# Six of eight projections of an attention batch in two halves, two steps apart (rope and latent layers)

## Chip, cores and metric

The kernel runs on one core of a Trainium2 chip. The metric is the device time in microseconds (us) from a run's start to its end, as a median of runs; lower is better. PE is TensorE, DVE VectorE, ACT ScalarE, POOL GpSimd, SP the engine whose queue issues most DMAs.

## The reference

Eight sublayers, each with a layernorm before and a residual after: decay attention, experts, rope attention, experts, causal attention, experts, latent attention, experts. x is 8 batches of 512 tokens of 256 values. The change is in two of them, rope and latent attention, each with 16 heads of 16 values. Rope, cut down:

```python
qkv = (x @ Wqkv).reshape(b, l, 3, H, DH)
q, k, v = (qkv[:, :, 0], qkv[:, :, 1], qkv[:, :, 2])
q = q * cos + rotate_half(q) * sin
k = k * cos + rotate_half(k) * sin
scores = jnp.einsum('bqhd,bkhd->bhqk', q, k) * scale
attn = jax.nn.softmax(scores, axis=-1)
out = jnp.einsum('bhqk,bkhd->bqhd', attn, v)
out = out.reshape(b, l, d)
return out @ Wo
```

Latent attention is the same with q = x (no projection of q), k and v from two projections in a row (folded into one beforehand by the kernel), and biases.

## The kernel before

Both layers are built by one function, `mha_pairs`. A batch is worked off in 32 **steps**, u = 0 to 31. A step stands for one tile of scores: 128 keys of one pair of heads against 512 queries. At step u of batch b each engine has a fixed list, written out by hand:

- PE: the scores for the exponential (`exp_scores`, L2354), called **E(u)** below; the scores whose row maxima will be needed 16 steps later (`max_scores`, L2341), **T(u)**; on odd steps the value sums (`value_sums`, L2367), **V(u)**, eight matmul records in the trace, or four; and at the steps of the table `USES` a projection (`work`).
- ACT: the exponential of E(u) (L2476), **X(u)**; then the copy of the projection that PE made at step u - 1; after X(u) with u = 2, 10, 18, 26 a copy of four heads' value sums (`take_heads`).
- DVE: if an output projection (Wo0 or Wo1) was made at step u - 1, its sum with the residual and its statistics (`add_out`, L2585 to L2593); then the row maxima of T(u) (L2552), **M(u)**; at u = 0, 8, 16, 24 the splitting of maxima into two halves of float16, after u = 9 and 25 the reciprocal of totals; at the steps of `ROTATE_AT` the shuffle of a projected chunk of k or q (`rotate`, L2544).
- POOL: for each rotation a **chain** of five operations (L2135 to L2156) that makes the rotated chunk and its float16 parts, chains 0 to 3 for k0, q0, k1, q1; the normalising of a batch two ahead; the scaling of heads.
- SP: writes the parts to DRAM and loads them in another layout (`load_half`), half 0 for heads 0 to 7 and half 1 for heads 8 to 15; moves row maxima, heads and totals in the same manner. Its order is a fixed list, which the change leaves.

The scores lie in three places of PSUM in turn, in the order T(u), E(u+1), T(u+1) and so on. So E(u) waits for M(u-2), and T(u) for X(u-1). T(16) of batch b is the first to read half 0 of batch b+1, T(0) the first to read half 1 of the batch. All projections share one place of PSUM, `psM`: each waits until the one before was copied or added (`m_taken`).

The eight projections of a batch are k0, q0, v0, v1, k1, q1 (for the next batch; k0 is the first 128 columns of k) and Wo0, Wo1 (for the batch before). Each is four matmul records of 512 columns or eight of 256 in the trace. xT0 and xT1 are transposes of the normalised input of the batch two ahead. Latent has no q0 and q1; its chains 1 and 3 rotate xT instead.

Of the kernel before, what the change touches and what calls it, by code (L numbers as in the profile page):

```python
# [2000 lines left out]
def mha_pairs(nc, g, ins, project_q, biased, results):  # L2001
# [11 lines left out]
    USES = [(0, "k0"), (2, "q0"), (6, "v0"), (10, "v1"), (14, "k1"), (16, "q1"), (20, "Wo0"), (22, "Wo1"), (26, "xT0"),  # L2013
            (30, "xT1")]
    if not project_q:
        USES = [(u, name) for u, name in USES if name[0] != "q"]
    OF_BATCH = {"xT0": 2, "xT1": 2, "k0": 1, "q0": 1, "k1": 1, "q1": 1, "v0": 1, "v1": 1, "Wo0": -1,
# [4 lines left out]
    ROTATE_AT = [2, 4, 16, 18]  # L2022
    NORMALISE_AT, PV_AT = 6, 1
    INVERT_AT, SCALE_AT = (25, 9), (28, 12)

    def uses_at(b, u):

        return [(name, b + OF_BATCH[name]) for at, name in USES if at == u and 0 <= b + OF_BATCH[name] < NB]

# [14 lines left out]
    with ExitStack() as ctx:  # L2044
# [261 lines left out]
        def _(pe):  # L2306
            def work(name, nb):

                if turn[name, nb]:
                    pe.wait_ge(m_taken, turn[name, nb])  # L2310
# [5 lines left out]
                elif kind in "kq":  # L2316
                    w = wk if kind == "k" else wq
                    for c in range(2):
                        last = pe.matmul(psM[:, :], w[:, c, n * P:(n + 1) * P], xnT[:, c, :], start=(c == 0), stop=(c == 1))
                else:  # L2320
                    if kind == "Wo":
                        pe.wait_ge(heads_scaled, 2 * nb + 2)
                    src, w = (xnT, wv) if kind == "v" else (attnT, wo)
                    for t in range(2):
                        for c in range(2):
                            tok = (2 * n + t) * P
                            last = pe.matmul(psM[:, t * D:(t + 1) * D], src[:, c, tok:tok + P], w[:, c, :],
                                             start=(c == 0), stop=(c == 1))
                last.then_inc(m_ready, 1)
# [58 lines left out]
            for b in range(NB):  # L2388
                for u in range(STEPS):
# [3 lines left out]
                    if u % 2 == PV_AT:  # L2393
                        if u > PV_AT:
                            value_sums(b, u // 2 - 1)
                        elif b:
                            value_sums(b - 1, 15)
                    for name, nb in uses_at(b, u):
                        work(name, nb)
# [724 lines left out]
```

## Time and profile before

| | |
|---|---|
| time, median of 3 runs | 2896.77 us (2890.14 to 2900.31) |
| the profiled execution | 2895.65 us |
| its span, first to last instruction | 2893.9 us |
| PE busy | 2258.5 us (78%) |
| DVE busy | 1916.9 us (66%) |
| ACT busy | 1515.0 us (52%) |
| POOL busy | 953.3 us (33%) |
| TensorE's mean granted clock | 0.898 of 2.4 GHz |

Shares of the whole span say little, since eight sublayers have different limits. Rope's loop of eight batches lies from about 964 to 1415 us, latent's from 2145 to 2600 us. There the timelines of single engines and tables of stretches cut at a T(0) or T(16) are to be read.

### The profile page before, as it was taken

The numbers are of one execution on the slowest core, as the hardware profiler recorded it, in microseconds if no ns is written. First come the engines' busy times: TensorE is split into PE (matmuls) and PEld (weight loads), VectorE is DVE, ScalarE is ACT, GpSimd is POOL, SyncE is SP. The second block draws the span as 40 slices with busy tenths as digits, with TensorE's granted clock in tenths as the row PEclk, the third lists the DMA queues.
The fourth block names the chain that finished last, engine by engine and source line by source line (L and its number), as shares of the span: only waits on it lengthen the run. The fifth ranks groups of instructions, "written<-read, shape, count | busy, mean of one in ns | idle before, by whom it ended". The sixth has DMA issues, their size and how long they took to land. (4 is left out here: it accounts for less than half of the span.)

```text
span 2893.9 us, 40103 instructions
## 1 busy us (share of the span) xinstructions
PE 2258.5 (78%) x13166; PEld 1120.7 (39%) x13166; DVE 1916.9 (66%) x4453; ACT 1515.0 (52%) x2394; POOL 953.3 (33%) x883
## 2 busy tenths in 40 slices
PE   4799999998665788888567687399768888874698
PEld 2344444443543222222156455256422222213465
DVE  5788888886536888888362444578478888754343
ACT  2476666777523477767552333255237667662122
POOL 0332222330133346453023310445326456413111
PEclk7799999999887799999889799599869999995799
DMA  7556565560155133333216100455323323224242
GB/s 244 186 184 184 172 184 176 177 191 24 71 171 155 54 94 94 94 98 94 87 47 206 53 1 32 170 199 219 138 75 100 99 83 104 83 69 154 92 141 78
DMA packets 220385, 352.90 MB, mean 122 GB/s; under 512 B 39781, under 2 KB 165768, under 8 KB 215444
## 3 DMA queue, kind: packets, MB, share of 16 engines
q1 hardware_dynamic: 204644, 300.92, 33.4%
q0 software_dynamic: 15536, 49.41, 5.0%
q8 instruction: 108, 1.77, 0.3%
q14 instruction: 97, 0.79, 0.1%
HBM read 181.71 MB, written 168.89 MB: 121 GB/s over the span
## 5 line engine op out<-in xcount | busy, mean ns | idle before, releaser
L1816 DVE CUSTOM_DVE_ANT_0 decay_junk<-decay_scores_q,decay_corr 128x512 bf16<-128x512 f32 x512 | 338.5, 685 | 109.9 <-PE decay_scores_q L1553 108.2
L1733 ACT ACTIVATE decay_probs<-decay_scores_k 128x512 f32<-128x512 f32 x512 | 294.4, 597 | 189.3 <-PE decay_scores_k L1572 154.0
L2476 ACT ACTIVATE latent_probs<-latent_scores,latent_escale 128x1024 f32<-128x1024 f32 x256 | 280.0, 1114 | 154.8 <-PE latent_scores L2354 154.4
L2552 DVE TENSOR_REDUCE rope_mx<-rope_scores 128x2 f32<-128x1024 f32 x256 | 308.7, 1217 | 72.3 <-PE rope_scores L2341 69.6
L2476 ACT ACTIVATE rope_probs<-rope_scores,rope_escale 128x1024 f32<-128x1024 f32 x256 | 280.3, 1114 | 145.5 <-PE rope_scores L2354 145.1
L2552 DVE TENSOR_REDUCE latent_mx<-latent_scores 128x2 f32<-128x1024 f32 x256 | 307.3, 1217 | 71.6 <-PE latent_scores L2341 70.7
L1553 PE MATMUL decay_scores_q<-decay_KS,decay_QS 96*128 96x512 bf16 x512 | 204.4, 400 | 36.4 <-DVE decay_mx L1816 23.3
L1569 PE MATMUL decay_scores_k<-decay_QS,decay_KS 99*128 99x384 bf16 (+3 forms) x512 | 156.9, 307 | 14.8 <-DMA decay_QS<-decay_mT 7.0
L2367 PE MATMUL latent_out_heads<-latent_probs,latent_Vaug 128*32 128x512 f32 x1024 | 143.0, 631 | 6.3 <-ACT latent_Osb L2467 4.0
L2341 PE MATMUL latent_scores<-latent_KS,latent_QS 48*128 48x512 f16 x512 | 104.3, 406 | 54.2 <-ACT latent_probs L2476 38.1
L2367 PE MATMUL rope_out_heads<-rope_probs,rope_Vaug 128*32 128x512 f32 x1024 | 137.5, 609 | 6.4 <-ACT rope_Osb L2467 4.0
L2341 PE MATMUL rope_scores<-rope_KS,rope_QS 48*128 48x512 f16 x512 | 101.6, 395 | 51.9 <-ACT rope_probs L2476 38.8
L1597 PE MATMUL decay_out_heads<-decay_probs,decay_Vaug 128*32 128x512 f32 x1024 | 141.2, 624 | 0.8 <-DVE decay_probs L1828 0.8
L208 PE MATMUL experts_logits_results<-experts_we,experts_xT 128*128 x384 | 113.7, 424 | 14.4 <-ACT experts_xT L262 6.4
L2354 PE MATMUL latent_scores<-latent_QS,latent_KS 50*128 50x512 f16 x512 | 102.2, 400 | 23.7 <-DVE latent_mx L2552 23.2
L1569 PEld LDWEIGHTS decay_scores_k<-decay_QS,decay_KS 99*128 99x128 bf16 x512 | 49.4, 97 | 176.6 <-issue 87.1
L58 POOL DMA_INDIRECT dispatched<-experts_XN,experts_slot x64 | 62.7, 979 | 144.7 <-DVE experts_slot L337 100.0
L348 DVE TENSOR_TENSOR experts_y<-experts_logits_results,experts_be 128x256 f32<-128x256 f32 x96 | 39.7, 424 | 104.9 <-PE experts_logits_results L208 71.2
L2354 PE MATMUL rope_scores<-rope_QS,rope_KS 50*128 50x512 f16 x512 | 99.2, 388 | 8.9 <-DVE rope_mx L2552 8.7
L1572 PE MATMUL decay_scores_k<-decay_QS,decay_KS 99*128 99x256 bf16 (+2 forms) x384 | 104.8, 274 | 0.0
L765 ACT ACTIVATE experts4x_hT<-experts4x_inner 128x512 f16<-128x512 f32 x64 | 38.2, 597 | 125.5 <-PE experts4x_inner L669 125.5
L1828 DVE COPY_PREDICATED decay_probs<-decay_later,decay_scores_q 128x512 f32<-128x512 uint32 x128 | 93.2, 729 | 12.1 <-ACT decay_scores_q L1737 12.1
(445 smaller groups left out, 4979.2 us busy)
## 6 DMA issues: line engine op xcount, KB each, us to landing
decay_KS<-decay_parts_dram SPq DMA_DIRECT2D x64, 384.0 KB
decay_QS<-decay_parts_dram SPq DMA_DIRECT2D x64, 384.0 KB
decay_parts_dram<-decay_parts SPq DMA_DIRECT2D x56, 384.0 KB, 3.1
experts3x_w<-in_w_dram SPq DMA_DIRECT2D x16, 1024.0 KB, 11.3
weight_parts<-experts3x_w SPq DMA_DIRECT2D x8, 2048.0 KB, 7.6
experts4x_w<-weight_parts SPq DMA_DIRECT2D x8, 2048.0 KB, 8.1
decay_parts_dram<-decay_parts SPq DMA_DIRECT2D x56, 256.0 KB, 3.3
experts_xin<-dispatched SPq DMA_DIRECT2D x96, 128.0 KB
```

The source lines that it names most:

```text
L208: last = pe.matmul(psL[:, n % 2, 0:D], xT[:, n % 2, c, :], we[:, c, bass.ds(at, D)], start=(c == 0), stop=(c == 1))
L1553: pe.matmul(psA[:, A_BANK[k], :], QS[0:96, 0, c, hh, qt * P:(qt + 1) * P], KS[0:96, NV - 1, c, hh, :], start=True, stop=True).then_inc(a_r ...
L1569: last = pe.matmul(psB[:, s % 2, 0:end], KS[:, 1, c, hh, keys], QS[:, 0, c, hh, 0:end], start=True, stop=True)
L1572: last = pe.matmul(psB[:, s % 2, end:S], KS[:, 0, c, hh, keys], QS[:, 1, c, hh, end:S], start=True, stop=True)
L1597: last = pe.matmul(psO[32 * h:32 * h + 32, :], Vaug[:, b % 2, kt, 4 * grp + h, :], probs[:, (b * 16 + kk) % PSLOTS, h, :], start=(kt == 0) ...
L1733: act.activation(probs[:, (b * 16 + kk) % PSLOTS, h, :], psB[:, s % 2, :], ACT.Exp, scale=scale).then_inc(exp_done, 1)
L1816: dve.tensor_tensor_reduce(junk[:, a % 2, :], psA[:, A_BANK[k], :], corr[:, qt, :], 1.0, -3.0e38, ALU.mult, ALU.max, mx[:, grp % 2, qt, h: ...
L2341: last = pe.matmul(psS[:, slot_of("top", n), y, :], QS[rows, nb % 2, c, l, qt * P:(qt + 1) * P], KS[rows, nb % 2, c, l, :], start=True, st ...
L2354: last = pe.matmul(psS[:, slot_of("exp", b * STEPS + u), y, :], KS[rows, b % 2, c, l, kt * P:(kt + 1) * P], QS[rows, b % 2, c, l, :], star ...
L2367: last = pe.matmul(psO[32 * h:32 * h + 32, :], Vaug[:, b % 2, kt, 4 * grp + h, :], probs[:, kk % 2, h, :], start=(kt == 0), stop=(kt == 3))
L2476: act.activation(probs[:, kk % 2, 2 * (u % 2):2 * (u % 2) + 2, :], psS[:, slot_of("exp", n), :, :], ACT.Exp, scale=escale[:, 0:1]).then_in ...
L2552: dve.tensor_reduce(mx[:, grp % 2, :, hp, qt], psS[:, slot_of("top", n), :, :], AX.X, ALU.max).then_inc(a_done, 1)
```

## The change

The table of uses now names the step at which a projection is finished; a new table `BEGIN` names the step at which its first half is made. For q0, v0, v1, k1, Wo0 and Wo1 the first half is made two steps ahead of the second. For k and q a half is one of the two chunks of 128 values summed over; for v and Wo it is one of two tiles of 128 tokens. k0 and q1 stay whole. Copies on ACT and `add_out` on DVE stay whole and follow the second half. Rotations, normalising, one reciprocal and one scaling move to later steps with them. In latent, without q0 and q1, five projections of six are made in halves.

```diff
-    USES = [(0, "k0"), (2, "q0"), (6, "v0"), (10, "v1"), (14, "k1"), (16, "q1"), (20, "Wo0"), (22, "Wo1"), (26, "xT0"),
+    USES = [(0, "k0"), (4, "q0"), (8, "v0"), (12, "v1"), (16, "k1"), (18, "q1"), (22, "Wo0"), (26, "Wo1"), (28, "xT0"),
             (30, "xT1")]
+    BEGIN = {"q0": 2, "v0": 6, "v1": 10, "k1": 14, "Wo0": 20, "Wo1": 24}
...
-    ROTATE_AT = [2, 4, 16, 18]
-    NORMALISE_AT, PV_AT = 6, 1
-    INVERT_AT, SCALE_AT = (25, 9), (28, 12)
+    ROTATE_AT = [2, 6, 18, 20]
+    NORMALISE_AT, PV_AT = 8, 1
+    INVERT_AT, SCALE_AT = (26, 9), (30, 12)
...
-            def work(name, nb):
+            def work(name, nb, halves=(0, 1)):
 
-                if turn[name, nb]:
+                if turn[name, nb] and 0 in halves:
                     pe.wait_ge(m_taken, turn[name, nb])
...
-                    for c in range(2):
+                    for c in halves:
                         last = pe.matmul(psM[:, :], w[:, c, n * P:(n + 1) * P], xnT[:, c, :], start=(c == 0), stop=(c == 1))
                 else:
-                    if kind == "Wo":
+                    if kind == "Wo" and 0 in halves:
                         pe.wait_ge(heads_scaled, 2 * nb + 2)
...
-                    for t in range(2):
+                    for t in halves:
...
-                last.then_inc(m_ready, 1)
+                if 1 in halves:
+                    last.then_inc(m_ready, 1)
...
+                    for name, nb in begun_at(b, u):
+                        work(name, nb, (0,))
                     for name, nb in uses_at(b, u):
-                        work(name, nb)
+                        work(name, nb, (1,) if name in BEGIN else (0, 1))
```

PE in rope, batch 1, steps 6 to 8 before: `rope_work<-rope_wv,rope_xnT` is v0, `rope_out_heads` a V.

```order
L2327 MATMUL rope_work<-rope_wv,rope_xnT 128x256 x4
L2354 MATMUL rope_scores<-rope_QS,rope_KS 128x512 x2
L2341 MATMUL rope_scores<-rope_KS,rope_QS 128x512 x2
L2367 MATMUL rope_out_heads<-rope_probs,rope_Vaug 32x512 x4
L2354 MATMUL rope_scores<-rope_QS,rope_KS 128x512 x2
L2341 MATMUL rope_scores<-rope_KS,rope_QS 128x512 x2
L2354 MATMUL rope_scores<-rope_QS,rope_KS 128x512 x2
```

The same place now:

```order
L2333 MATMUL rope_work<-rope_wv,rope_xnT 128x256 x2
L2361 MATMUL rope_scores<-rope_QS,rope_KS 128x512 x2
L2348 MATMUL rope_scores<-rope_KS,rope_QS 128x512 x2
L2374 MATMUL rope_out_heads<-rope_probs,rope_Vaug 32x512 x4
L2361 MATMUL rope_scores<-rope_QS,rope_KS 128x512 x2
L2348 MATMUL rope_scores<-rope_KS,rope_QS 128x512 x2
L2333 MATMUL rope_work<-rope_wv,rope_xnT 128x256 x2
L2361 MATMUL rope_scores<-rope_QS,rope_KS 128x512 x2
```

Two of v0's four matmuls (one tile of tokens) moved from step 6 to step 8, between T(8) and E(9).

DVE in rope, batch 1, from the splitting of maxima at step 16 to the one at step 24, before. `rope_mx` is an M (x2: two in a row), `rope_sh` a rotation, `X<-X,rope_work` and the three rows behind it one `add_out`:

```order
L2568 STREAM_TRANSPOSE rope_mpT<-rope_mp 128x32
L2544 STREAM_SHUFFLE rope_sh<-rope_f 128x512
L2552 TENSOR_REDUCE rope_mx<-rope_scores 128x2 x2
L2544 STREAM_SHUFFLE rope_sh<-rope_f 128x512
L2552 TENSOR_REDUCE rope_mx<-rope_scores 128x2 x2
L2585 TENSOR_TENSOR X<-X,rope_work 128x2x256
L2588 BN_STATS rope_st<-X 128x6 x2
L2591 BN_AGGR rope_mv<-rope_st 128x2 x2
L2593 COPY X<-rope_mv 128x2x2
L2552 TENSOR_REDUCE rope_mx<-rope_scores 128x2 x2
L2585 TENSOR_TENSOR X<-X,rope_work 128x2x256
```

The same place now:

```order
L2577 STREAM_TRANSPOSE rope_mpT<-rope_mp 128x32
L2561 TENSOR_REDUCE rope_mx<-rope_scores 128x2 x2
L2553 STREAM_SHUFFLE rope_sh<-rope_f 128x512
L2561 TENSOR_REDUCE rope_mx<-rope_scores 128x2 x2
L2553 STREAM_SHUFFLE rope_sh<-rope_f 128x512
L2561 TENSOR_REDUCE rope_mx<-rope_scores 128x2 x2
L2594 TENSOR_TENSOR X<-X,rope_work 128x2x256
L2597 BN_STATS rope_st<-X 128x6 x2
L2600 BN_AGGR rope_mv<-rope_st 128x2 x2
L2602 COPY X<-rope_mv 128x2x2
L2561 TENSOR_REDUCE rope_mx<-rope_scores 128x2 x2
```

Both rotations moved two steps back, the first sum of output from step 21 to 23 and the second from 23 to 27. The order of POOL's and SP's instructions is the same before and now; only what they wait for comes at other times.

## Rows read from the trace of the kernel before

**Rows 1.** The page's costliest groups: busy us, mean ns | idle before, what ended it.

```profile
L2476 ACT ACTIVATE rope_probs<-rope_scores,rope_escale 128x1024 f32<-128x1024 f32 x256 | 280.3, 1114 | 145.5 <-PE rope_scores L2354 145.1
L2552 DVE TENSOR_REDUCE rope_mx<-rope_scores 128x2 f32<-128x1024 f32 x256 | 308.7, 1217 | 72.3 <-PE rope_scores L2341 69.6
```

**Rows 2.** PE's timeline, rope batch 3, steps 12 to 16: start, length, [idle before].

```profile
1158.29 0.39 PE L2354 MATMUL rope_scores<-rope_QS,rope_KS 50*128 50x512 f16 x2
...
1159.95 0.39 PE L2341 MATMUL rope_scores<-rope_KS,rope_QS 48*128 48x512 f16 x2 [0.84 <-ACT rope_probs L2476]
1160.27 1.07 PE L2367 MATMUL rope_out_heads<-rope_probs,rope_Vaug 128*32 128x512 f32 x8
1161.27 0.39 PE L2354 MATMUL rope_scores<-rope_QS,rope_KS 50*128 50x512 f16 x2
1161.50 0.38 PE L2341 MATMUL rope_scores<-rope_KS,rope_QS 48*128 48x512 f16 x2
1161.81 1.98 PE L2319 MATMUL rope_work<-rope_xnT,rope_wk 128*128 128x512 f32 x4
1163.72 0.39 PE L2354 MATMUL rope_scores<-rope_QS,rope_KS 50*128 50x512 f16 x2
...
1165.26 0.39 PE L2354 MATMUL rope_scores<-rope_QS,rope_KS 50*128 50x512 f16 x2
1166.75 0.39 PE L2341 MATMUL rope_scores<-rope_KS,rope_QS 48*128 48x512 f16 x2 [1.10 <-DMA rope_QS<-rope_parts_dram]
```

**Rows 3.** Stretches, cut at T(0) or T(16): length, busy (instructions) by engine, clock, DMA.

```profile
core 0: us, PE busy (x) PEld busy (x) DVE busy (x) ACT busy (x) POOL busy (x), PEclk, DMA share, GB/s
996.20:1021.50 25.30, 20.76 (x143) 5.26 (x142) 21.78 (x28) 19.83 (x22) 11.07 (x10) 1.00 0.36 101
1021.50:1366.10 344.60, 305.10 (x1866) 98.00 (x1864) 284.33 (x397) 243.14 (x262) 172.16 (x152) 1.00 0.33 95
1136.50:1166.80 30.30, 26.66 (x160) 8.44 (x156) 23.39 (x28) 21.89 (x24) 18.39 (x16) 1.00 0.32 91
1166.80:1194.40 27.60, 24.44 (x158) 8.03 (x158) 24.81 (x39) 18.81 (x21) 11.07 (x10) 1.00 0.34 97
2201.60:2549.20 347.60, 292.43 (x1820) 92.51 (x1816) 285.14 (x397) 238.58 (x250) 192.18 (x177) 0.96 0.33 94
2231.00:2260.90 29.90, 25.11 (x152) 8.14 (x154) 25.73 (x39) 18.70 (x20) 11.04 (x10) 0.89 0.32 90
2290.30:2316.90 26.60, 22.34 (x152) 7.37 (x154) 24.81 (x39) 18.62 (x20) 11.04 (x10) 1.00 0.34 100
```

**Rows 4.** POOL's timeline, rope batch 3: chain 0's first, chain 1's first and last.

```profile
1142.84 1.27 POOL L2135 TENSOR_TENSOR rope_fc<-rope_f,rope_tab 128x512 f32<-128x512 f32 x1 [4.09 <-DVE rope_sh L2544]
...
1148.62 1.27 POOL L2135 TENSOR_TENSOR rope_fc<-rope_f,rope_tab 128x512 f32<-128x512 f32 x1
...
1153.29 1.16 POOL L2156 TENSOR_TENSOR rope_parts<-rope_fc,rope_parts 128x512 f16<-128x512 f32 x1
```

**Rows 5.** SP's DMA queue, rope batch 3: row maxima written, then the four half loads.

```profile
1155.41 0.58 SPq L2218 DMA_DIRECT2D rope_tops_dram<-rope_mpT  x1
...
1159.88 0.82 SPq L2211 DMA_DIRECT2D rope_KS<-rope_parts_dram  x2
1160.75 0.89 SPq L2211 DMA_DIRECT2D rope_QS<-rope_parts_dram  x2
```

**Rows 6.** DVE's timeline, rope batch 3: a rotation; an addition between pairs of maxima.

```profile
1146.13 0.75 DVE L2544 STREAM_SHUFFLE rope_sh<-rope_f 128x512 f32<-128x512 f32 x1
...
1178.10 2.35 DVE L2552 TENSOR_REDUCE rope_mx<-rope_scores 128x2 f32<-128x1024 f32 x2
1180.37 0.68 DVE L2585 TENSOR_TENSOR X<-X,rope_work 128x512 f32<-128x512 f32 x1
...
1182.23 2.35 DVE L2552 TENSOR_REDUCE rope_mx<-rope_scores 128x2 f32<-128x1024 f32 x2
```

**Rows 7.** PE's timeline, latent batch 1: a wait for a maximum, then a Wo.

```profile
2235.02 0.39 PE L2354 MATMUL latent_scores<-latent_QS,latent_KS 50*128 50x512 f16 x2 [1.65 <-DVE latent_mx L2552]
...
2237.91 2.76 PE L2327 MATMUL latent_work<-latent_wo,latent_attnT 128*128 128x256 f32 x8
```

More of the change, by code:

```diff
@@ L2011, in mha_pairs @@
     KQ_TOP = 8.0 if project_q else 4.0 / Q_RAISE
-    USES = [(0, "k0"), (2, "q0"), (6, "v0"), (10, "v1"), (14, "k1"), (16, "q1"), (20, "Wo0"), (22, "Wo1"), (26, "xT0"),
+    USES = [(0, "k0"), (4, "q0"), (8, "v0"), (12, "v1"), (16, "k1"), (18, "q1"), (22, "Wo0"), (26, "Wo1"), (28, "xT0"),
             (30, "xT1")]
+    BEGIN = {"q0": 2, "v0": 6, "v1": 10, "k1": 14, "Wo0": 20, "Wo1": 24}
     if not project_q:
         USES = [(u, name) for u, name in USES if name[0] != "q"]
+        BEGIN = {name: u for name, u in BEGIN.items() if name[0] != "q"}
     OF_BATCH = {"xT0": 2, "xT1": 2, "k0": 1, "q0": 1, "k1": 1, "q1": 1, "v0": 1, "v1": 1, "Wo0": -1,
@@ L2021, in mha_pairs, with begun_at @@
     END_USES = [(n, NB - 1) for n in ("Wo0", "Wo1")]
-    ROTATE_AT = [2, 4, 16, 18]
-    NORMALISE_AT, PV_AT = 6, 1
-    INVERT_AT, SCALE_AT = (25, 9), (28, 12)
+    ROTATE_AT = [2, 6, 18, 20]
+    NORMALISE_AT, PV_AT = 8, 1
+    INVERT_AT, SCALE_AT = (26, 9), (30, 12)
     def uses_at(b, u):
         return [(name, b + OF_BATCH[name]) for at, name in USES if at == u and 0 <= b + OF_BATCH[name] < NB]
+    def begun_at(b, u):
+        return [(name, b + OF_BATCH[name]) for name, at in BEGIN.items() if at == u and 0 <= b + OF_BATCH[name] < NB]
     turn = {use: n for n, use in enumerate(FIRST_USES + [x for b in range(NB) for u in range(STEPS) for x in uses_at(b, u)]
```

## Prediction, on record before the changed kernel ran

> Names as above: step u of a batch has E(u), the exponential's scores, T(u), the maximum's scores of step u+16, on odd steps V(u), the value sums, and at some steps a projection; X(u) is ACT's exponential, M(u) DVE's maximum of T(u).
>
> **What bounds the kernel now.** First the page's groups: in each of the two layers 256 exponentials and 256 maxima, and idle time that they spend waiting for PE [rows 1]. So look at PE's timeline. A pair of steps without a projection takes 1161.27 - 1158.29 = 2.98 us, of which PE stands 0.84: T(13) needs X(12), which ends 1.66 after E(12) was issued. The pair with k1 takes 1165.26 - 1161.27 = 3.99: E to T 0.23, T to projection 0.31, projection 1.91, V 1.00 [rows 2]. Such pairs alternate in much of a batch. Two halves of 0.96 would give, on PE alone, 0.23 + 0.31 + 0.96 + 0.23 = 1.73 (over the 1.66) + 0.32 + 1.00 = 3.05 a pair, so 6.10 in the place of 6.97. That is the promise: nearly 0.9 for each projection that is split.
>
> But the last row shows another bound: T(16) stood 1.10 us for the DMA that brings the next batch's rotated keys and queries. Cut the batch there. From T(0) to T(16) is the first part, from T(16) to the next T(0) the second: 30.3 and 27.6 in rope's batch 3; over the six full batches 344.6 us, or 57.4 each, for rope and 347.6, or 57.9, for latent, whose second parts are 29.9 and 26.6 in turn [rows 3]. With rope's second part at 27.6 its first is 29.8 on average; latent's is 57.9 - 28.4 = 29.5.
>
> **The first part.** What T(16) waits for can be followed back. The k0 projection at step 0 is copied by ACT and rotated by DVE at step 2; POOL's chain of five operations runs 1142.84 to 1148.62, the next chain from 1148.62 to 1154.45 [rows 4]. SP then writes the parts, writes the row maxima at 1155.41, and issues the four loads of the half from 1159.88 to 1161.64 [rows 5]; T(16) goes at 1166.75. From T(0) at 1136.5 this is 6.3 + 11.6 + 12.3 = 30.2. Nothing of it is shortened: k0 stays whole at step 0, the rotation at step 2, POOL's operations and the order of SP's queue are the same. Chain 1's rotation goes from step 4 to 6. T(0) to T(2) stays 3.9, then in rope two pairs of 3.05 bring T(6) to 10.1; M(6) starts 0.4 later, the rotation 1.15 behind that, and it takes 0.75 [rows 6]: 12.4, where POOL is free at 12.1. With the start of POOL that is +0.4 (rope); in latent, where q has no projection and steps 2 to 6 take 5.96, T(6) is at 9.9 and the price 0.2. SP's other waits (row maxima of step 8, ACT's copy at step 10) come earlier than before and are not last. So the first parts become 30.2 and 29.7. PE would be there at 3.9 + 0.2 + 7 x 3.1 = 25.9: its whole gain, about 4.3 us, becomes waiting at T(16), and everything behind T(16) on PE's queue, E(17) and with it ACT and DVE, waits too.
>
> **The second part.** It gets k1's second half, q1 still whole but at step 18, Wo0 at 20 and 22, Wo1 at 24 and 26, then xT0 (28) and xT1 (30). PE has 0.96 more work here than before, from rows 3: 24.4 + 1.0 in 27.6. DVE has 24.8 busy there and still the same: two maxima take 2.27, an addition with its statistics 1.86 (1180.37 to 1182.23) [rows 6]. I laid the steps out with these numbers from T(16) = 0: T(18) 3.0, q1 waits for k1's copy and ends at 5.5, T(20) 7.2, T(22) 10.5, T(24) 13.5. The addition of Wo0, now at DVE's step 23, runs 12.2 to 14.1, M(23) ends at 15.3, so E(25) waits 0.5; the addition of Wo1 at step 27 runs 19.4 to 21.3, so E(29), which needs M(27), stands 1.4. T(32) comes at 27.4, against 27.6: where the halves leave PE free, DVE's unsplit addition is last. Latent, without q1, comes to 26.4; before it was 26.6 in one batch and 29.9 in the next.
>
> The load of half 1 is near too: with the rotation of k1 moved from step 16 to 18 and of q1 to 20, POOL's second pair of chains runs 5.3 to 16.9; before, the row maxima of step 24 were later than the parts. From a chain's end to the T that waits took 12.3 in the first part, with a wait for the row maxima's return inside it; without that, somewhat more than half of the time from 1155.41 to 1159.88 is gone: some 9.7. So T(32) isn't before 26.6 (or 29.2 with all 12.3). I take 9.7, as SP has no such wait at this place: no price in rope, 0 to 1 in latent. It does bind in batch 0, whose second part has no Wo and is 25.3 [rows 3].
>
> **The clock.** TensorE ran at 2.4 GHz through all six rope batches (1.00), and at 0.89 in latent's 29.9 us stretch [rows 3]. There PE had stood 1.65 for a maximum, and behind it a Wo took 2.76, not 1.99 [rows 7]: the lower level, 1.2 GHz, for some microseconds. A stretch with two such places costs 29.9 - 26.6 = 3.3, or 1.65 each. A wait of 4.3 is longer than any of these, so I count one fall in each batch at T(16), in both layers. Of the 1.65 the wait itself hides a part; laid out with the first 3 us after T(16) at half speed, T(20) comes 1.4 later and T(32) 1.3. Value 1.3, ends 0 and 1.7 a batch. The Trainium skill, "TensorE: Matmul & The Clock Gate", section "HAM oscillation — how this bites in real kernels", says the same against this change: matmuls that wait for a DMA between bursts find the clock down and start each burst cold. By that page every batch pays; by rope's own rows, where a wait of 1.10 left 1.00, none does; the sum differs by 14 x 1.3 = 18 us.
>
> **Other parts.** xT0 from 26 to 28 and POOL's normalising from 6 to 8: behind chain 1 in POOL's queue either way, no price: chain 2's rotation at 18 comes 30.2 + 5.3 - 18.3 = 17 us after chain 1's end, where it was 15 before. POOL's scaling of heads from 28 to 30 waits for its DMA until the next batch in both. The last batch has no T from step 16: pairs go by two exponentials, 2.2, or with a whole Wo by 0.23 x 2 + 1.91 + 1.00 and a little, 3.5; halves give 2.45: 11.4 - 9.8 = 1.6 less a layer.
>
> **The sum.** Rope, six batches: 0.4 - 0.2 + 1.3 = +1.5, +9.0. Latent, six: 0.2 + (26.4 + 1.3 - 28.4) = -0.5, -3.0. Batch 0: +0.4 and 25.3 to 27.3, +2.4; latent the same, +4.8 in all. Last batches -3.2. Together +7.6 on 2895.65, the profiled execution, which is 1.1 below the median: 2903.3, as a median 2904.
>
> **Rivals.**
> 1. No fall of the clock at T(16), or all of it inside the wait: 14 x 1.3 less, 2886. For it: rope kept 1.00. Against: its waits were 1.1, not 4.3.
> 2. Slower for good: DVE's additions at steps 23 and 27. If E(25) or E(29) stands over about 1.6, as at 2235.02, the clock falls a second time and the work behind it, two halves and two transposes, doubles, which holds up DVE in turn. Priced as latent's bad batches, another 1.65 in each of twelve (19.8), and 0.5 for the load of half 1 in six (3): 2927. I have 1.4 at E(29), so little is needed.
> 3. The promise is kept: the half is loaded as early as PE wants it, because the copies, POOL or the DMAs run ahead in a batch that is shorter. First parts of 26 to 27: -3.2 in each of twelve, 2850 to 2865. Against: the chain starts at k0's copy, which the change doesn't move, and its 30.2 have no slack in them.
> That the halves aren't made apart has no chance: PE's order has them so.
>
> **Numbers.** Forecast (one fall a batch) 0.50, from 2897 to 2912, of it 0.29 within 0.3% and 0.21 slower. Rival 1: 0.17, 2880 to 2892, 0.11 faster and 0.06 same. Rival 2: 0.26, 2912 to 2935, slower. Rival 3: 0.07, faster. 0.3% (8.7 us) is about what a measurement of this kernel tells from no change. Faster 0.18, same 0.35, slower 0.47. The range 2883 to 2926 leaves out rival 3, a piece of 1 and the tail of 2.
>
> **What would show it.** Right: pairs of 3.05 at steps 2 to 14; one wait of some 4 us for the DMA at T(16) in each batch, in both layers; first parts within 0.5 of 30.2 and 29.7; the clock below 1.00 after it; E(29) waiting for DVE. Wrong: first parts under 29, a granted clock of 1.00 in rope, or second parts over 30.

## Result, and the profile after

The changed kernel takes 2952.48 us (median of 9 runs, 2944.37 to 2964.79); the kernel before, run beside it, 2892.36 (10 runs). The ratio is 1.0206, with a 95% interval from 1.0186 to 1.0226: slower by 2.1%, above the upper end of the forecast range (2926).

The head of the page of the changed kernel:

```profile
span 2948.3 us, 40103 instructions
PE 2304.9 (78%) x13166; PEld 1121.6 (38%) x13166; DVE 1922.1 (65%) x4453; ACT 1524.0 (52%) x2394; POOL 952.3 (32%) x883
```

The number of instructions is that of before, and DVE, ACT and POOL are busy as long as before within 10 us. PE is busy 46 us longer with the same matmuls, so they ran slower. The stretches of the six full batches, first as rope's six, then the first and second part of rope's batch 3, then latent's six, with the columns of [rows 3]:

```profile
1023.80:1394.80 371.00, 331.28 (x1868) 98.35 (x1864) 285.71 (x396) 247.52 (x262) 172.17 (x152) 0.92 0.31 89
1148.80:1178.80 30.00, 26.25 (x158) 8.02 (x154) 21.76 (x27) 21.77 (x23) 18.45 (x16) 0.98 0.32 96
1178.80:1210.70 31.90, 29.61 (x160) 8.63 (x158) 25.73 (x39) 19.57 (x21) 11.08 (x11) 0.85 0.28 85
2235.10:2603.70 368.60, 306.48 (x1820) 91.15 (x1818) 291.68 (x396) 240.98 (x250) 193.09 (x178) 0.93 0.31 89
```

Against [rows 3] rope's six went from 344.6 to 371.0 (+26.4) and latent's from 347.6 to 368.6 (+21.0). The two batches 0 add 3.3 and 6.1. That is 56.8; the spans differ by 54.4, so the rest of the kernel gave back 2.4. The granted clock over rope's six fell from 1.00 to 0.92, and in the second part of batch 3 it is 0.85.

PE's waits in rope's six batches, longest first: waiting line <- line waited for, us in total, times, longest. Before:

```profile
PE rope_scores L2341 <- ACT rope_probs L2476: 25.1, 31, 0.8
PE rope_scores L2354 <- DVE rope_mx L2552: 8.0, 7, 1.2
PE rope_scores L2341 <- DMA rope_QS<-rope_parts_dram: 4.0, 6, 1.1
```

After:

```profile
PE rope_scores L2348 <- DMA rope_QS<-rope_parts_dram: 24.1, 6, 4.9
PE rope_scores L2361 <- DVE rope_mx L2561: 13.5, 12, 2.2
PE rope_scores L2361 <- DMA rope_QS<-rope_tops_dram: 1.7, 1, 1.7
PE rope_scores L2348 <- ACT rope_probs L2485: 0.4, 1, 0.4
```

The change did what it says: the 31 waits of 0.8 us for an exponential, 25.1 us in all, are gone but for one of 0.4. Six waits for the load of half 0, one in each batch at T(16), 3.2 to 4.9 long, took 20.1 of it (24.1 - 4.0), and waits for DVE another 5.5. So PE stands about as long as before (39.7 us after 37.1), but in one piece of 4 us in the place of five short ones. What that does can be read behind T(16) on PE's timeline, rope batch 3:

```profile
1178.64 0.61 PE L2348 MATMUL rope_scores<-rope_KS,rope_QS 48*128 48x512 f16 x2 [3.68 <-DMA rope_QS<-rope_parts_dram]
1179.17 2.07 PE L2325 MATMUL rope_work<-rope_xnT,rope_wk 128*128 128x512 f32 x2
...
1182.15 1.94 PE L2374 MATMUL rope_out_heads<-rope_probs,rope_Vaug 128*32 128x512 f32 x8
...
1187.31 1.07 PE L2374 MATMUL rope_out_heads<-rope_probs,rope_Vaug 128*32 128x512 f32 x8
...
1188.54 0.38 PE L2348 MATMUL rope_scores<-rope_KS,rope_QS 48*128 48x512 f16 x2
...
1192.09 1.13 PE L2333 MATMUL rope_work<-rope_wo,rope_attnT 128*128 128x256 f32 x4
...
1204.54 0.39 PE L2361 MATMUL rope_scores<-rope_QS,rope_KS 50*128 50x512 f16 x2 [1.60 <-DVE rope_mx L2561]
...
1205.08 1.91 PE L2374 MATMUL rope_out_heads<-rope_probs,rope_Vaug 128*32 128x512 f32 x8
```

The half of k1 takes 2.07 where a half takes 1.13 later, the value sums 1.94 and not 1.07: 1.2 GHz, for about 6 us of work behind the wait. T(20) comes 9.9 us after T(16), where the working without a fall had 7.2. Then E(29) stands 1.60 for a maximum, and the value sums behind it take 1.91 again: a second fall in the same batch. On DVE, in between:

```profile
1197.47 1.12 DVE L2570 TENSOR_SCALAR rope_mp<-rope_mx 128x16 f16<-128x16 f32 x1
```

The same operation takes 0.17 us at most other places. Here it runs beside the last operation of POOL's chain 3, 1197.39 to 1198.55, where the later rotations have moved that chain; before, chain 3 ended at 1181.34 and this splitting took 0.17 at 1184.49. The experiments below test whether POOL is the reason.

### The profile page after: what moved, and what is told of

It is laid out like the page before. It is cut to its first block and busy times, and to the rows that moved or that the text cites. A ratio compares the mean times of both kernels' runs of the same rounds, so it can differ in the third digit from the quotient of the medians.

```text
span 2948.3 us, 40103 instructions
## 1 busy us (share of the span) xinstructions
PE 2304.9 (78%) x13166; PEld 1121.6 (38%) x13166; DVE 1922.1 (65%) x4453; ACT 1524.0 (52%) x2394; POOL 952.3 (32%) x883
## 5 line engine op out<-in xcount | busy, mean ns | idle before, releaser
L1553 PE MATMUL decay_scores_q<-decay_KS,decay_QS 96*128 96x512 bf16 x512 | 204.0, 399 | 36.5 <-DVE decay_mx L1816 23.2
L2374 PE MATMUL rope_out_heads<-rope_probs,rope_Vaug 128*32 128x512 f32 x1024 | 145.1, 640 | 4.1 <-ACT rope_Osb L2476 2.4
L2361 PE MATMUL rope_scores<-rope_QS,rope_KS 50*128 50x512 f16 x512 | 103.7, 404 | 17.0 <-DVE rope_mx L2561 14.4
```

Source lines behind the costliest of these rows:

```text
L1553: pe.matmul(psA[:, A_BANK[k], :], QS[0:96, 0, c, hh, qt * P:(qt + 1) * P], KS[0:96, NV - 1, c, hh, :], start=True, stop=True).then_inc(a_r ...
L2361: last = pe.matmul(psS[:, slot_of("exp", b * STEPS + u), y, :], KS[rows, b % 2, c, l, kt * P:(kt + 1) * P], QS[rows, b % 2, c, l, :], star ...
L2374: last = pe.matmul(psO[32 * h:32 * h + 32, :], Vaug[:, b % 2, kt, 4 * grp + h, :], probs[:, kk % 2, h, :], start=(kt == 0), stop=(kt == 3))
```

## Experiments

Times are medians; ratios are against the kernel before, run beside each. The lengths of the parts and the lower clock are read from each kernel's profiled execution: a part's length is the mean of the six full batches, "lower clock" is the length of the falls to 1.2 GHz that begin in rope's six and in latent's six.

| kernel | time, us (ratio, interval) | rope first, second | latent first, second | lower clock, rope and latent |
|---|---|---|---|---|
| before | 2892 to 2899 | 29.8, 27.6 | 29.5, 28.4 | 0, 27 |
| changed | 2952.5 (1.0206, 1.0186 to 1.0226) | 30.6, 31.2 | 30.5, 31.0 | 58, 55 |
| short chains, changed | 2842.6 (0.9812, 0.9791 to 0.9833) | 26.6, 27.1 | 26.5, 26.1 | 0, 0 |
| short chains, before | 2880.7 (0.9945, 0.9924 to 0.9967) | 29.0, 27.7 | 28.2, 26.7 | 0, 0 |
| filled wait | 2915.7 (1.0053, 1.0030 to 1.0076) | 30.1, 27.9 | 30.1, 27.9 | 0, 0 |
| short statistics | 2924.5 (1.0098, 1.0069 to 1.0128) | 30.7, 29.7 | 30.3, 28.2 | 41, 41 |
| only Wo in halves | 2882.6 (0.9953, 0.9936 to 0.9969) | 29.8, 28.0 | 29.7, 26.4 | 7, 7 |
| only inputs in halves | 2963.3 (1.0230, 1.0203 to 1.0256) | 30.5, 32.3 | 30.0, 31.9 | 51, 68 |
| load first | 2945.9 (1.0161, 1.0134 to 1.0188) | 30.1, 30.5 | 29.6, 30.8 | 41, 55 |
| short path | 2878.6 (0.9947, 0.9928 to 0.9966) | 27.9, 28.4 | 27.3, 28.2 | 14, 3 |
| rows first | 2863.0 (0.9876, 0.9855 to 0.9897) | 26.4, 28.2 | 26.6, 28.6 | 3, 17 |
| late statistics | 2860.8 (0.9877, 0.9856 to 0.9899) | 27.0, 26.8 | 27.4, 26.8 | 0, 10 |
| short path, before | 2910.2 (1.0061, 1.0034 to 1.0089) | 30.7, 28.8 | 29.1, 29.5 | 17, 31 |
| short path, only Wo in halves | 2888.8 (0.9968, 0.9947 to 0.9989) | 30.7, 27.6 | 29.1, 26.5 | 14, 0 |

### Is POOL's chain what T(16) waits for?

The five operations of each chain on 64 columns from the second batch on, in the changed kernel. The kernel leaves out the other 448 columns of the rotation; its waits and DMAs stay:

```diff
+            W = S if nb == 0 else CHAIN_W
-            eng.tensor_tensor(fc[:, j % 2, :], turned_from(j)[1], tab[:, 0, :], ALU.mult).then_inc(cos_done, 1)
+            eng.tensor_tensor(fc[:, j % 2, 0:W], turned_from(j)[1][:, 0:W], tab[:, 0, 0:W], ALU.mult).then_inc(cos_done, 1)
...
-            eng.tensor_tensor(parts[:, j, 1, :], fc[:, j % 2, :], parts[:, j, 0, :], ALU.subtract).then_inc(low_done, 1)
+            eng.tensor_tensor(parts[:, j, 1, 0:W], fc[:, j % 2, 0:W], parts[:, j, 0, 0:W], ALU.subtract).then_inc(low_done, 1)
```

> The changed kernel, with POOL's five operations of each rotation chain (from the second batch on) done on 64 columns in the place of 512; the rest of each chunk keeps the first batch's values, so that part of the rotation is left out. All waits, DMAs and other operations stay. Theory (the chain from k0 to the load of half 0 is what T(16) waits for, and the clock falls because PE stands there): the wait for the DMA at T(16), 24.1 us over six rope batches, goes; first parts come to 26 to 27 us (from 30.6), the clock keeps 2.4 GHz at T(16), second parts come to 28 to 29.5 (from 31.2), and the whole to 2862 us, 2850 to 2880. Rival (halves cost by themselves, by waits for copies and for DVE): the whole stays over 2930.

And in the kernel before:

> The kernel before with the same short chains, so the same part of the rotation is left out. Theory (before, the chain bound T(16) by only 0.5 to 1.5 us): rope's first parts 29.0 (from 29.8), second 27.6; latent's first parts 28, second 26.6 in all batches or falls of the clock in some; the whole about 2877, 2868 to 2888. With the chain out of the way the halves are worth about 1 us a batch, so this lies 5 to 20 us above the changed kernel with short chains. Rival (halves cost by themselves): this kernel is faster than the changed one with short chains.

Measured: 2842.6 and 2880.7. Rope's and latent's six batches with short chains in the changed kernel:

```profile
1017.90:1340.00 322.10, 308.93 (x1866) 95.73 (x1864) 279.60 (x397) 246.55 (x263) 74.55 (x152) 1.00 0.35 101
2175.10:2490.60 315.50, 285.31 (x1818) 89.05 (x1816) 279.05 (x397) 239.85 (x251) 94.91 (x177) 1.00 0.37 103
```

The clock is 1.00 in both, first parts are 26.6 and 26.5, where the working had put PE's readiness at 25.9. The changed kernel is 110 us faster for it, which is more than expected (2842.6 lies below the range from 2850), the one before 12 to 17, as expected. The rival falls: the halves are not slow by themselves, they are worth 38 us (2880.7 - 2842.6) once nothing else holds T(16). I had expected 15; the second parts were 27.1 and 26.1, not 28 to 29.5, since the short chains also take POOL away from beside DVE at step 24: the splitting there takes 0.17 in all of rope's six batches, and 1.10 to 1.13 in the changed kernel. So this experiment takes away more than the wait at T(16), and its 110 us aren't the price of that alone.

### What does the fall of the clock cost?

Four matmuls by zeros between E(16) and T(16), added to k1's open sum:

```diff
                     exp_scores(b, u)
+                    if u == 16 and b + 1 < NB:
+                        for _ in range(FILL):
+                            pe.matmul(psM[:, :], nought[:, :], xnT[:, 0, :], start=False, stop=False)
```

> The changed kernel with four more matmuls of 128x512 by a tile of zeros, about 1.0 us each, between E(16) and T(16): they add zero to k1's half-made sum and keep PE busy in its wait for the load. Theory (the fall of the clock behind the wait costs 2.5 us a batch, 6.8 us at 1.2 GHz): T(16) goes at the same time or up to 0.5 later, the clock stays at 2.4 GHz behind it, rope's T(18) to T(20) shorten, second parts come down from 31.2 by 2 to 2.7, the whole to 2922, 2912 to 2932. Rival (the clock is a symptom; DVE and the second load set the second part): second parts change by under 0.7, the whole stays within 2942 to 2960.

Measured: 2915.7, that is 37 us less than the changed kernel with more work on PE. Stretches of rope's six and latent's six batches, and the fill on PE's timeline:

```profile
1032.80:1380.60 347.80, 331.03 (x1914) 104.13 (x1913) 284.96 (x396) 246.64 (x262) 172.26 (x152) 1.00 0.32 94
2224.00:2572.00 348.00, 307.69 (x1866) 97.47 (x1865) 291.08 (x396) 239.98 (x250) 192.12 (x177) 1.00 0.33 94
```

```profile
1175.69 3.70 PE L2402 MATMUL rope_work<-rope_xnT,rope_nought 128*128 128x512 f32 x8
1179.33 0.39 PE L2350 MATMUL rope_scores<-rope_KS,rope_QS 48*128 48x512 f16 x2
1179.65 1.12 PE L2327 MATMUL rope_work<-rope_xnT,rope_wk 128*128 128x512 f32 x2
```

First parts stay at 30.1, second parts come to 27.9, which is 3.3 and 3.1 less where 2 to 2.7 were expected. K1's half behind the wait takes 1.12, not 2.07, and T(20) comes 7.2 after T(16). So of +26.4 and +21.0 in the full batches, 23.2 and 20.6 hang on the clock: 43.8 us, or 3.65 a batch, of it 3.2 in the second part. The symptom rival falls. E(29)'s wait for DVE is still there, 1.6 to 2.2 in every batch, and brought no fall here: rope's and latent's clock is 1.00 throughout.

The second parts of the changed kernel show two falls apart. Behind T(16) the clock fell in all twelve full batches. Where E(29) brought no second one, second parts are 29.8 to 29.9 in rope and 29.4 to 30.5 in latent, so that the first fall costs 2.0 and 1.9 over the filled kernel's 27.9. With a second fall, in four batches of rope and three of latent, they are 31.7 to 31.9 and 31.7 to 32.7, another 2.0 and 2.3. The length of the wait doesn't tell the two kinds apart. In rope's batch 2 PE stood 1.61 at E(29), and the value sums behind it took 1.07:

```profile
1143.91 0.39 PE L2361 MATMUL rope_scores<-rope_QS,rope_KS 50*128 50x512 f16 x2 [1.61 <-DVE rope_mx L2561]
...
1144.44 1.07 PE L2374 MATMUL rope_out_heads<-rope_probs,rope_Vaug 128*32 128x512 f32 x8
```

The same holds in the kernel before. Latent's wait of 1.65 at E(19), from which the prediction read its price, stands in batch 2 as well, without a fall behind it; the Wo takes 1.99 there, not 2.76:

```profile
2294.31 0.39 PE L2354 MATMUL latent_scores<-latent_QS,latent_KS 50*128 50x512 f16 x2 [1.65 <-DVE latent_mx L2552]
...
2296.38 1.99 PE L2327 MATMUL latent_work<-latent_wo,latent_attnT 128*128 128x256 f32 x8
```

With the wait filled, two operations of latent's DVE at steps 23 and 24 still show what POOL's chains cost:

```profile
2324.88 1.03 DVE L2607 COPY X<-latent_mv 128x4 f32<-128x4 f32 x1
...
2328.10 1.14 DVE L2575 TENSOR_SCALAR latent_mp<-latent_mx 128x16 f16<-128x16 f32 x1
```

Both take 0.17 with short chains. Together they are 1.8 us, which is what latent's second part has over that of the short chains (27.9 and 26.1). In rope it is the splitting alone, some 0.8 of 27.9 - 27.1. So POOL's chains beside DVE lengthen the second part in all twelve batches.

### Is DVE the second bound?

```diff
-                    dve.bn_stats(st[:, t, :], X[:, i + t, :]).then_inc(bns_done, 1)
+                    dve.bn_stats(st[:, t, :], X[:, i + t, 0:16]).then_inc(bns_done, 1)
```

This kernel leaves out 240 of the 256 values of each statistic.

> The changed kernel with DVE's two batch statistics of each output sum taken over 16 values in the place of 256 (so mean and variance of later layernorms are taken from a part of the row), which shortens each addition on DVE by about 0.7 us. Theory (E(29) stands 1.6 us for DVE's maximum and this brings the second fall of the clock): the wait falls to 0.9 or less, the second fall is absent in most batches, second parts come down by 1 to 2 us in both layers, the whole to 2932, 2922 to 2942. The wait at T(16) stays as it is. Rival (DVE isn't the second bound): the whole stays within 2945 to 2960.

Measured: 2924.5, 28 us less. PE's waits in rope's six batches:

```profile
PE rope_scores L2348 <- DMA rope_QS<-rope_parts_dram: 23.4, 6, 5.2
PE rope_scores L2361 <- DVE rope_mx L2561: 10.8, 12, 1.7
```

The waits for DVE go from 13.5 to 10.8, which is 2.7 in rope, but second parts fall by 1.5 and 2.8 each. The larger part is again time at the lower clock: 41 and 41 us after 58 and 55. E(29) stands 1.0 to 1.1 in ten of the twelve batches, a little over the 0.9 expected, and none of these has a fall behind it. Of the two that stand longer (1.70 and 1.54) the first has one. So DVE's room bears on whether a second fall comes.

### Which halves lose?

Only Wo in halves:

```diff
-    USES = [(0, "k0"), (4, "q0"), (8, "v0"), (12, "v1"), (16, "k1"), (18, "q1"), (22, "Wo0"), (26, "Wo1"), (28, "xT0"),
+    USES = [(0, "k0"), (2, "q0"), (6, "v0"), (10, "v1"), (14, "k1"), (16, "q1"), (22, "Wo0"), (26, "Wo1"), (28, "xT0"),
             (30, "xT1")]
-    BEGIN = {"q0": 2, "v0": 6, "v1": 10, "k1": 14, "Wo0": 20, "Wo1": 24}
+    BEGIN = {"Wo0": 20, "Wo1": 24}
-    ROTATE_AT = [2, 6, 18, 20]
-    NORMALISE_AT, PV_AT = 8, 1
+    ROTATE_AT = [2, 4, 16, 18]
+    NORMALISE_AT, PV_AT = 6, 1
```

> One part of the change alone: Wo0 and Wo1 in halves (20/22, 24/26) with their later steps; q0, v0, v1, k1, q1 whole and the rotations at the steps of the kernel before. Theory: first parts stay as before (rope 29.8, latent 29.5, waits of 0.5 to 1.5 at T(16), no fall there); second parts have E(29) waiting 1 to 1.6 us for DVE, with a fall of the clock in some batches: 27.5 to 29.5. The whole at 2905, 2895 to 2920. Rival (the loss comes mostly from DVE's additions behind the halves of Wo): the whole is at 2925 or more.

Only q0, v0, v1 and k1 in halves:

```diff
-    USES = [(0, "k0"), (4, "q0"), (8, "v0"), (12, "v1"), (16, "k1"), (18, "q1"), (22, "Wo0"), (26, "Wo1"), (28, "xT0"),
+    USES = [(0, "k0"), (4, "q0"), (8, "v0"), (12, "v1"), (16, "k1"), (18, "q1"), (20, "Wo0"), (22, "Wo1"), (26, "xT0"),
             (30, "xT1")]
-    BEGIN = {"q0": 2, "v0": 6, "v1": 10, "k1": 14, "Wo0": 20, "Wo1": 24}
+    BEGIN = {"q0": 2, "v0": 6, "v1": 10, "k1": 14}
...
-    INVERT_AT, SCALE_AT = (26, 9), (30, 12)
+    INVERT_AT, SCALE_AT = (25, 9), (28, 12)
```

> The other part alone: q0, v0, v1 and k1 in halves with rotations at 2, 6, 18, 20; Wo0 whole at 20, Wo1 whole at 22, xT0 at 26, reciprocal and scaling as before. Theory (the wait at T(16) and the fall of the clock behind it are most of the loss): first parts 30.5, a fall of 3.4 to 6.8 us behind T(16) in every batch, second parts 30 to 30.5, the whole at 2936, 2925 to 2950. Rival (additions behind halves of Wo): the whole is within 10 us of the kernel before.

Measured: 2882.6 and 2963.3, both outside what was expected (2895 to 2920, 2925 to 2950). The halves of Wo alone are faster than the kernel before by 0.5%: latent's second parts come from 28.4 to 26.4, and its clock from 0.96 to 0.99, since the two additions no longer follow each other at two steps' distance: E(25) stood 1.6 to 2.0 for DVE before, and 0.7 at most here. The time that I expected (2905) was 22 us too high: of the falls that I feared at E(29), one came, in rope's last full batch behind a wait of 1.83; two in latent followed the 1.65 at E(19), which latent's kernel before has too. The input halves alone lose 2.3%, about as much as the whole change. Second parts of 32 were worse than the 30 to 30.5 expected: a fall in every batch of rope, with a second one in two, and two falls in five of latent's six; and with both Wo whole at steps 20 and 22, E(25) stands 2.4 for DVE in nearly every batch (1.2 in rope before). The loss is theirs.

### Can the path to T(16) be shortened?

The four loads directly behind the parts in SP's queue, otherwise the changed kernel:

```diff
                     write_parts(b + 1, 0)
                     write_parts(b + 1, 1)
+                    load_half(b + 1, 0)
                 write_rows(b, 2)
...
                 write_heads(b, 0)
-                if more:
-                    load_half(b + 1, 0)
```

> The changed kernel with one group moved in SP's queue: the four loads of half 0 right behind the writes of its parts, ahead of the row maxima, shares and heads that stood between them. Theory (the path from POOL's chain 1 through SP's queue to T(16) is the bound of the first part): the loads are issued 2.4 us earlier after chain 1, T(16) goes 2 to 2.4 us earlier (first parts 28.0 to 28.6), its wait is 1.5 to 2.5 us, the clock falls for 3.4 us in the place of 6.8 or not at all; the whole at 2900, 2880 to 2920. Rival (the DMA's own transfer or contention is the bound): first parts change by under 0.5.

Measured: 2945.9, above the expected range (2880 to 2920). The loads were issued 2 us sooner, but first parts shortened by 0.6 and 0.9 only. PE's wait shows why:

```profile
1183.86 0.61 PE L2360 MATMUL rope_scores<-rope_QS,rope_KS 50*128 50x512 f16 x2 [2.63 <-DMA rope_QS<-rope_tops_dram]
```

It is E(16) now, one instruction ahead of T(16), that waits: for the row maxima, whose load stands behind the half's in the same queue. Moving one transfer forward had made another one last. The next run keeps this order and shortens the rest of the path:

```diff
+                    if b + 1 < NB and u in ROTATE_AT[:2]:
+                        rotate(b + 1, ROTATE_AT.index(u))
+                        cosines(dve, b + 1, ROTATE_AT.index(u))
                     if top_of(b, u) is not None:
                         maxima(top_of(b, u))
...
-                        cosines(pool, b + 1, j)
+                        if j > 1:
+                            cosines(pool, b + 1, j)
+                        else:
+                            pool.wait_ge(rot_done, (b + 1) * 4 + j + 1)
```

> The changed kernel, complete in its computation, with the path to T(16) shortened in three places: the loads of half 0 first in SP's queue as in the run before; DVE's rotations of steps 2 and 6 ahead of that step's maximum; and for these two chains the product with the cosines (1.27 us on POOL) on DVE. Theory: chain 1 ends at T(0) + 16, the loads land at T(0) + 26, about where PE is ready: first parts 26.3 to 27, no wait over 1 at T(16), clock 2.4 GHz there, second parts 27.9 as with the filled wait, the whole at 2872, 2860 to 2890, so 0.3 to 1.2% faster than the kernel before. Rival (DVE becomes the bound of the first part, or POOL's shared work slows DVE): first parts over 28 and the whole over 2895.

Measured: 2878.6, in the expected range, but with first parts of 27.9 and 27.3 (26.3 to 27 expected), as E(16) still waits for its row maxima. Third, SP's queue in another order:

```diff
                 if more:
                     write_parts(b + 1, 0)
-                    write_parts(b + 1, 1)
-                    load_half(b + 1, 0)
                 write_rows(b, 2)
-                if b:
-                    write_shares(b - 1, 1)
+                if more:
+                    write_parts(b + 1, 1)
                 load_rows(b, 2)
+                if more:
+                    load_half(b + 1, 0)
                 if b:
+                    write_shares(b - 1, 1)
                     load_shares(b - 1, 1)
```

> The run with the short path, with SP's queue in another order: row maxima for E(16) written between the parts of chain 0 and of chain 1, and loaded ahead of the half, which is loaded ahead of shares and heads. In the last two runs E(16) stood 1.2 and 2.6 us for those row maxima. Theory: this wait goes, T(16) at T(0) + 26.6 in rope and 26.5 in latent (from 27.9 and 27.3), no fall of the clock there, second parts 27.9; the whole at 2862, 2850 to 2875. Rival (the DMA's own time is the bound now): first parts stay over 27.3 and the whole over 2872.

Measured: 2863.0, with first parts of 26.4 and 26.6, as expected, and second parts of 28.2 and 28.6 (27.9 expected). PE's waits in rope's six batches:

```profile
PE rope_scores L2361 <- DVE rope_mx L2561: 13.7, 14, 2.2
PE rope_scores L2361 <- DMA rope_QS<-rope_tops_dram: 1.0, 1, 1.0
PE rope_scores L2348 <- ACT rope_probs L2485: 0.5, 1, 0.5
PE rope_scores L2348 <- DMA rope_QS<-rope_parts_dram: 0.4, 1, 0.4
```

The DMA's 24.1 us are down to 0.4. This kernel leaves nothing out of the computation and is 1.2% faster than the one before, 3.0% faster than the changed one. What is left is DVE, and E(29)'s waits of 1.6 to 2.2 brought falls again in three of twelve batches, although none came at T(16). One of them, in rope's batch 2:

```profile
1124.92 0.45 PE L2361 MATMUL rope_scores<-rope_QS,rope_KS 50*128 50x512 f16 x2 [1.61 <-DVE rope_mx L2561]
...
1125.72 1.93 PE L2374 MATMUL rope_out_heads<-rope_probs,rope_Vaug 128*32 128x512 f32 x8
```

So the statistics of Wo1's output were moved to step 0 of the next batch:

```diff
                 emptied(dve, f"Wo{j}", nb)
-                for t in range(2):
-                    dve.bn_stats(st[:, t, :], X[:, i + t, :]).then_inc(bns_done, 1)
...
+                if j == 0 or nb >= NB - 2:
+                    statistics(nb, j)
...
+                    if u == 0 and b > 1:
+                        statistics(b - 2, 1)
```

> The same, with the statistics of Wo1's output (not its sum) moved on DVE from step 27 to step 0 of the next batch, behind the splitting of maxima, where k0 is made whole and DVE has room. Theory: E(29) waits under 0.5 for DVE, second parts come to 27.0 (from 27.9), first parts stay; the whole at 2850, 2840 to 2865. Rival (DVE's load in the first part has no room): first parts grow by what second parts lose and the whole is within 5 us of the run before.

Measured: 2860.8, and against the kernel before the same ratio as without it (0.9877 and 0.9876). In the profiled execution E(29) waits 0.5 in ten of twelve batches and 1.05 in two, and no fall follows it in any. Second parts are shorter by 1.4 and 1.9, first parts longer by 0.6 and 0.8, so the rival comes true in part, and its span, 2849.2, is 14.4 below the other's. The medians don't bear that out, so whether this step gains anything stays open.

### Do the halves matter, or only the path?

The kernel before, and the one with only Wo in halves, each with the same short path (DVE's and POOL's edit of the short path and SP's order of "rows first", over their own order of steps; the statistics stay in place):

```diff
+                    if b + 1 < NB and u in ROTATE_AT[:2]:
+                        rotate(b + 1, ROTATE_AT.index(u))
+                        cosines(dve, b + 1, ROTATE_AT.index(u))
...
-                    if b + 1 < NB and u in ROTATE_AT:
+                    if b + 1 < NB and u in ROTATE_AT[2:]:
```

The kernel before:

> The kernel before, all projections whole, with the same short path (DVE takes rotations of steps 2 and 4 first and the product with the cosines, SP's queue in the new order). Theory: T(16) no longer waits for DMA; first parts 29.0 in rope and 28.2 in latent, PE with its 0.84 us waits being the bound; second parts as before; the whole at 2881, 2873 to 2889, so 10 to 25 us above the one with halves. Rival (the short path alone is the gain and halves bring nothing): the whole is within 5 us of the version with halves.

The kernel with only Wo in halves and the same short path:

> The kernel with only Wo0 and Wo1 in halves (2882.6 us) and the short path. Theory: first parts 29.0 and 28.2 (from 29.8 and 29.7), second parts 27.6 and 25.7; the whole at 2869, 2860 to 2878, above the version with all six in halves. Rival: halves of q0, v0, v1 and k1 bring nothing with the path short either, and this is as fast or faster than the version with all six.

Measured: 2910.2 and 2888.8, both above the expected ranges (2873 to 2889, 2860 to 2878). The first is slower than the plain kernel before; the second is not faster than without the short path (0.9968 and 0.9953, and the intervals overlap). DVE's rotation and its product with the cosines now stand ahead of M(4), and with q0 whole at step 2 there is no room there. PE in the first of them, rope, steps 5 and 6:

```profile
1152.45 1.07 PE L2367 MATMUL rope_out_heads<-rope_probs,rope_Vaug 128*32 128x512 f32 x8
1154.66 0.39 PE L2354 MATMUL rope_scores<-rope_QS,rope_KS 50*128 50x512 f16 x2 [1.15 <-DVE rope_mx L2552]
```

and DVE in front of it:

```profile
1151.10 0.72 DVE L2544 STREAM_SHUFFLE rope_sh<-rope_f 128x512 f32<-128x512 f32 x1
1151.86 1.61 DVE L2135 TENSOR_TENSOR rope_fc<-rope_f,rope_tab 128x512 f32<-128x512 f32 x1
1153.39 3.48 DVE L2552 TENSOR_REDUCE rope_mx<-rope_scores 128x2 f32<-128x1024 f32 x3
```

The product takes 1.61 here, beside the last operation of POOL's chain 0, and 0.69 for chain 0's own. First parts of 30.7 are the cost. So the rival that only the path gains falls, within this form of the path: it pays with the input halves, whose rotation lies at step 6, and not without them. SP's new order alone on the kernel before wasn't tried; how much it would bring there is open.

## Why the prediction was wrong

What it said of the path and of the wait at T(16) was right. The step that failed is the clock's term, one fall in each batch with "Value 1.3, ends 0 and 1.7 a batch". That fall came in all twelve full batches and cost 2.0 in rope and 1.9 in latent; a second one at E(29), which the sum put at nothing and left to rival 2, came in seven of the twelve and cost 2.0 and 2.3. In the second parts the clock took 3.2 a batch.

- **Pairs.** Forecast 3.05, measured 3.14: a half takes 1.07 to the next instruction, not half of 1.91. Right but for 0.1.
- **The first part.** Forecast 30.2 and 29.7, measured 30.6 and 30.5. That it is bound by the path from k0 through POOL and SP to the load, and that the whole gain turns into one wait at T(16), was right and is shown by the short chains (26.6 and 26.5) and, with nothing left out, by "rows first" (26.4 and 26.6). In batch 3, chain 1's end is 0.6 later than before, not 0.4. Batch 1 of each layer starts behind a wait of 1.7 and 2.4 for row maxima with a further fall, and has first parts of 32.2 and 31.5. The terms of PE's own 25.9 add up to 25.8; in "rows first", where hardly anything held T(16), rope's first part took 26.3 in batches 1 to 3.
- **The first fall.** I took 3 us at half speed, from a stretch where PE had stood 1.65. The lower clock lasted 6.8 us in eleven of twelve batches and 3.4 in one. It begins up to 3.0 before T(16), inside the wait, so 3.4 to 6.5 us of it lay on work. In batch 3 T(20) came 2.7 later than without a fall, not 1.4. The upper end of 1.7 was a bound from a shorter wait, and nothing in the rows made it an upper bound for a longer one. The price of 1.65 was also tied to the wait in front of it, where the stretch of 26.6 that it was taken against has the same wait of 1.65 and no fall.
- **The second fall,** rival 2's mechanism, came together with the forecast's own; its wait was 1.60 where I had 1.4, and I had priced 1.65 for it. The point "from about 1.6" can't be kept: waits of 1.60 to 2.19 at E(29) had a fall behind them in seven of twelve batches of the changed kernel, none of twelve with the wait at T(16) filled, two of twelve in the short path and three in "rows first". That a fall at T(16) makes the second one likelier fits these counts, but "rows first" has it without the first; what decides stays open. Waits of 1.1 and less at E(29) (short and late statistics) had none.
- **The second part without a fall.** Forecast 27.4 and 26.4, measured with the filled wait 27.9 and 27.9. Missing were DVE's operations beside POOL's chains: one of about 1.0 and not 0.17 in rope, two in latent. I had moved POOL's chains in my working and DVE's splitting too, and not asked what runs beside what. With short chains the second parts are 27.1 and 26.1.
- **Batch 0** cost 3.3 and 6.1, forecast 2.4 each. The last batches and the rest gave back 2.4, forecast 3.2.
- **Sum.** Forecast +7.6, measured +54.4 between the profiled executions. Of the difference of 47, the clock's term in the second parts is 12 x (3.2 - 1.3) = 23, some 8 of it the size of the first fall and 15 the second falls; second parts without a fall are 6 x 0.5 + 6 x 1.5 = 12; first parts 6 x 0.4 + 6 x 0.8 = 7; batches 0 are 5 and the rest 1. The rounded terms give 48.

The Trainium skill, "TensorE: Matmul & The Clock Gate", "HAM oscillation — how this bites in real kernels", had spoken for a cold start after each wait for a DMA; the trace agrees, with a fall at each of the twelve and 0.92 and 0.93 over the two layers, and filling the wait brought 1.00. On DVE's slow operations the Trainium skill's "GPSIMD Engine Reference", "Specifications", says that GpSimd shares its SBUF interfaces with VectorE, and names VectorE's instructions with two inputs in SBUF or in a two-port mode as those that contend. The product of two tiles, 1.61 and not 0.69 beside the chain, is of the first kind and agrees; whether the splitting and the COPY ran in such a mode no run here shows.

## What to carry to other kernels

Spreading work evenly over an engine's idle gaps gains only up to the next path that crosses the loop: follow the wait that ends last there back to its start, and see if the change moves any link of it. If it moves none, the gain comes together as one wait, and on TensorE one wait of 4 us cost more here than five of 0.8: the clock fell at each of the long ones and at none of the short ones. Shorten that path first (here another order of DMA issues, two rotations taken ahead of their step's maximum, and their products moved from GpSimd, 1.27 us each, to VectorE, 0.69), and the same halves bring 1.2% in the place of a loss of 2.1%. If it can't be shortened, fill the wait: that took back the clock's part, 37 us, and left the kernel 0.5% slower than before. And when work moves on one engine, ask what it will run beside on the others.

## What the runs showed of the hardware

- Behind waits of 3.2 to 5.2 us at T(16) the clock fell to 1.2 GHz in all twelve full batches, for 6.8 us in eleven and 3.4 in one, and cost 1.9 to 2.0 us each; up to 3.0 us of a fall lay inside the wait. 31 waits of up to 0.8 us in rope before brought none (1.00).
- Waits of 1.60 to 2.19 us can go either way: 1.65 at latent's E(19) before was followed by a fall in batch 1 and by none in batch 2; at E(29), seven of twelve, none of twelve, two and three of twelve (the changed kernel, the filled wait, the short path, "rows first").
- Matmuls by zeros into an open sum hold the clock: 3.7 us of them in each of fourteen waits made the kernel 37 us faster.
- VectorE beside GpSimd: a TENSOR_SCALAR on 16 columns took 1.12 us and not 0.17, a COPY of 4 columns 1.03 and not 0.17, a product of two 128x512 tiles 1.61 and not 0.69, while the maxima out of PSUM kept their 1.23. GpSimd is held up too: its own product beside VectorE's took 1.67 to 1.78 and not 1.27 (the kernel before with the short path).
